# Near position bias in bf16 by four 64-column matmuls, with other slots for VectorE's work

**Profile.** The page is one execution under the profiler, slowest core; times in us unless marked ns, Lnnn a source line. Parts: engine busy times, 40 slices in busy tenths (PEclk is TensorE's granted clock), DMA queues, the critical chain, the costliest instruction groups (busy, mean ns, idle before and its releaser), DMA issues.

```text
span 482.5 us, 10906 instructions
## 1 busy us (share of the span) xinstructions
PE 435.7 (90%) x3447; PEld 365.3 (76%) x3447; DVE 315.4 (65%) x935; ACT 248.1 (51%) x585; POOL 237.0 (49%) x321
## 2 busy tenths in 40 slices
PE   1999988989999898799999899999888999999990
PEld 0888877878999775577777677777658987888880
DVE  3776877877766583485859486856536666554772
ACT  3745543444544556255556447464665554554541
POOL 8267797655643314134454353514346468533441
PEclk9999999989999998899999899999999999999996
DMA  8981121224130101130212111110022222223522
GB/s 237 298 128 57 50 84 38 70 56 111 51 99 28 53 23 41 49 88 25 63 45 62 39 50 42 48 44 18 20 88 63 68 79 94 61 62 106 152 75 78
DMA packets 50633, 35.51 MB, mean 74 GB/s; under 512 B 5754, under 2 KB 47706, under 8 KB 50538
## 3 DMA queue, kind: packets, MB, share of 16 engines
q1 hardware_dynamic: 45140, 23.90, 19.8%
q0 software_dynamic: 4784, 10.54, 6.4%
q10 hardware_dynamic: 656, 0.40, 0.4%
HBM read 15.37 MB, written 13.01 MB: 59 GB/s over the span
## 4 chain that ended last, share of the span: by engine, by line
PE 56%; DVE 7%; issue 7%; ACT 5%; POOL 4%; DMA 4%; ACTq 1%; SPq 1%; POOLq 0%; DVEq 0%
PE bank L1490 7%; PE bank L1483 5%; PE bank L1587 5%; PE bank L1626 4%; PE bank L1472 4%; PE bank L1611 4%; PE bank L1473 4%; PE bank L1474 4%; PE bank L1590 3%; PE bank L1591 3%; POOL yp L538 2%; PE bank L1614 2%; PE bank L1615 2%; DMA qk_rows<-wd 2%; PE bank L1462 2%
## 5 line engine op out<-in xcount | busy, mean ns | idle before, releaser
L538 POOL DMA_INDIRECT yp<-scr,dest x77 | 76.4, 992 | 85.0 <-ACT scr L770 64.0
L1263 DVE TENSOR_REDUCE nm<-bank 128x2 f32<-128x512 f32 x128 | 84.1, 685 | 39.9 <-PE bank L1591 38.0
L877 ACT ACTIVATE stage<-bank 128x512 f32<-128x512 f32 x128 | 74.1, 596 | 70.0 <-PE bank L1615 64.0
L1490 PE MATMUL bank<-wd,scr 128*128 (+1 forms) x462 | 64.9, 277 | 1.3 <-ACT scr L763 1.3
L1472 PE MATMUL bank<-wu,xbT 128*128 x154 | 62.3, 405 | 2.1 <-DVE xbT L1129 1.8
L1137 DVE COPY scr<-bank 128x256 f32<-128x256 f32 x77 | 32.5, 423 | 46.0 <-PE bank L1483 45.5
L1490 PEld LDWEIGHTS bank<-wd,scr 128*128 128x128 f32 (+1 forms) x462 | 60.6, 192 | 1.8 <-issue 1.7
L1587 PE MATMUL bank<-qk_rows 126*128 126x256 bf16 x256 | 51.3, 283 | 3.5 <-DMA qk_rows<-lev 3.2
L1611 PE MATMUL bank<-qk_rows 128*128 128x256 bf16 x256 | 50.3, 279 | 4.2 <-DMA qk_rows<-wd 3.4
L1474 PE MATMUL bank<-wu,xbT 128*128 x154 | 50.0, 325 | 0.0
L1473 PE MATMUL bank<-wu,xbT 128*128 x154 | 50.0, 324 | 0.0
(11 more groups left out here) (218 smaller groups left out, 951.8 us busy)
## 6 DMA issues: line engine op xcount, KB each, us to landing
qk_rows<-lev SPq DMA_DIRECT2D x96, 64.0 KB
scr<-xs SPq DMA_DIRECT2D x77, 64.5 KB, 1.8
stage<-yp SPq DMA_DIRECT2D x8, 256.0 KB, 3.7
scr<-yp SPq DMA_DIRECT2D x6, 256.0 KB, 3.0
stage<-in_w SPq DMA_DIRECT2D x8, 176.0 KB, 4.4
stage<-in_v SPq DMA_DIRECT2D x8, 176.0 KB, 4.8
xs<-qk_rows SPq DMA_DIRECT2D x3, 451.5 KB, 11.1
yp<-scr,dest POOLq DMA_INDIRECT x77
```

The costliest lines, as they stand in the source:

```text
L538: nc.gpsimd.indirect_dma_start(out=yp[PHASE[n]][:, :], out_offset=bass.IndirectOffsetOnAxis(ap=dest[:, n:n + 1], axis=0), in_=ysb[:, n % Y ...
L877: nc.scalar.activation(probs[:, g % RING, kt, 2 * (hp % 2):2 * (hp % 2) + 2, :], psS2[(b * 16 + j) % 3][:, :].rearrange("p (h n) -> p h n" ...
L1263: nc.vector.tensor_reduce(nm[:, qt, 2 * hp:2 * hp + 2], psS1[i % 2][:, :].rearrange("p (h n) -> p h n", h=2), AX.X, ALU.max, negate=True). ...
L1490: i = nc.tensor.matmul(ph[n % len(ph)][:, 3 * P:4 * P], hTs[0:w, n % 2, k * P:(k + 1) * P], wd[0:w, bass.ds(experts[n], 1), k, :].rearrang ...
```

**Old kernel.**

| | value |
|---|---|
| time, median of 3 (lowest to highest) | 485.3 us (485.0 to 485.55) |
| profiled execution, its time / its span | 484.32 us / 482.5 us |
| PE busy | 435.7 us (90%) |
| PEld busy | 365.3 us (76%) |
| DVE / ACT / POOL busy | 315.4 / 248.1 / 237.0 us |
| 150 to 163 us (last blocks before attention) | PE busy 11.20 of 13.00 us, granted clock 1.00 |
| 190 to 220 us (attention) | PE busy 25.57 of 30.00 us, DVE 17.56, granted clock 0.92 |
| 220 to 250 us (attention) | PE busy 28.89 of 30.00 us, DVE 21.15, granted clock 1.00 |
| 310 to 340 us (attention) | PE busy 29.83 of 30.00 us, DVE 20.05, granted clock 1.00 |
| mean granted TensorE clock | 0.978 |

**Reference program.**

```python
def ffn(x):                      # 2048 rows in all: B=8, N=256, D=128; E=8 experts, top 2, F=352
    scores = softmax(x @ router_w); wk, idx = top_k(scores, 2)
    h = gelu(x @ w1[e]) * (x @ v1[e]); y = h @ w2[e]
    return sum(wk * y[idx]) + bias
def attention(x):                # 16 heads of 8
    q, k, v = split_heads(x @ qkv_w.T); q, k = rope(q), rope(k)
    diff = minimum(pos[None, :] - pos[:, None], 0)
    w = softmax(q @ k.T * SCALE + diff * slopes[:, None, None] * 8)
    return (w @ v) @ proj_w.T + proj_b
x = x + 0.5 * ffn(layernorm(x))
x = x + attention(layernorm(x))
x = x + 0.5 * ffn(layernorm(x))
```

**Patch.** The near part now covers four diagonal squares of 32 by 32 in each tile in place of the one of 128 by 128, and the far rows take in all the rest, in seven steps of 32 (`FARS`). The near bias is one bf16 tensor with its three parts in partitions 0 to 95 and zeros below; four matmuls of 64 columns (32 keys of two heads), each with its own 128 by 128 bf16 selection matrix as weights, add it. ACT's 32 `near_high` and DVE's 32 `near_low` operations are replaced by 16 DVE operations (`near_part`). The far rows are built once, go to DRAM and come back in 12 DMAs for each of the three ring buffers; those of the third buffer are issued at the beginning of attention. Pass 1 units stand in other slots, as do DVE's combine of the expert outputs and the second half of the rotation; `grow` loads and GpSimd's operations for the normalization move with them.

```diff
+NEAR = 32
+FARS = N // NEAR - 1
+ROWS_LANDED = 16 * (4 * 3 + 1)
+
+FV = N + NEAR * (FARS - 1)
+FK = NEAR * (FARS - 1)
...
-S1_SLOTS = [1, 1, 2, 2, 0, 1, 1, 2, 2, 2, 1, 1, 0, 0, 0, 0]
-S1_LATE = [0, 0, 0, 1, 1, 1, 2, 2, 2, 2, 2, 2, 1, 0, 0, 0]
+S1_SLOTS = [1, 2, 1, 2, 1, 1, 1, 2, 2, 1, 1, 1, 0, 0, 0, 0]
+S1_LATE = [0, 0, 0, 0, 0, 1, 2, 2, 2, 2, 2, 2, 2, 1, 0, 0]
...
-    return 13 if b == 1 else 12
+    return 14 if b == 1 else 12
...
-    per = [2, 2, 2, 2, 1, 1] + [2] * 11
-    return range(sum(per[:n]), sum(per[:n + 1])) if n < len(per) else range(0)
+    at = [2, 3, 4, 5, 9, 10, 11, 12, 16, 17, 18, 19, 20, 21, 22, 23]
+    return [at.index(n)] if n in at else []
...
-        near_hi = [sb(f"near_hi{i}", [P, H, P], F32R) for i in range(2)]
-        near_lo = [sb(f"near_lo{i}", [P, H, P], F32R) for i in range(2)]
+        near = [sb(f"near{i}", [P, H, NEAR], BF16) for i in range(2)]
+        near_t, near_m = sb("near_t", [P, H, NEAR]), sb("near_m", [P, H, NEAR], BF16)
+        far_rows = sb("far_rows", [H, 8, FV], BF16)
...
+                if n == 5:
+                    sp.wait_ge(far_step, 10)
+                    sp.dma_start(d_far.rearrange("k h n -> h k n"), far_rows[:, :, :]).then_inc(far_out, 16)
+                if n == 6:
+                    sp.wait_ge(zero_done, 2 * RING)
+                    for i in range(RING):
+                        sp.dma_start(ks[i][S1_ROWS:S2_ROWS, :, :], ones_rows[6:8]).then_inc(stack_landed[i], 16)
+                for i, at in ((0, 7), (1, 16)):
+                    if at <= n < at + 3:
+                        if n == 7:
+                            sp.wait_ge(far_out, 16)
+                        far_in(i, n - at)
...
+            def far_in(i, level):
+
+                for dst, at, kind in ((ks[i], FAR, level), (qs[i], FAR, 6), (qs[i], FAR + 3, 3 + level), (ks[i], FAR + 3, 7)):
+                    sp.dma_start(dst[at + level:at + level + SPREAD * (FARS - 1) + 1:SPREAD, :, :],
+                                 bass.AP(d_far.tensor, kind * H * FV, [[NEAR, FARS], [FV, H], [1, N]])
+                                 ).then_inc(stack_landed[i], 16)
...
+            def grow_in(b):
+
+                sp.wait_ge(comb[0], 4 * (b - 2))
+                sp.dma_start(grow, pairs(0, b)).then_inc(g_landed, 16)
 
             blocks(0)
             for b in range(B):
                 if b == 0:
                     sp.dma_start(grow, pairs(0, 2)).then_inc(g_landed, 16)
-                if b + 3 < B:
-                    sp.wait_ge(comb[0], 4 * (b + 1))
-                    sp.dma_start(grow, pairs(0, b + 3)).then_inc(g_landed, 16)
+                    for level in range(3):
+                        far_in(2, level)
+                if b == 0:
+                    grow_in(3)
+                if b == 1:
+                    grow_in(4)
+                if b >= 2 and b + 4 < B:
+                    grow_in(b + 4)
                 if b + 2 < B:
-                    stack(b + 2)
+                    for level in range(3):
+                        if b == 1 and level == 2:
+                            grow_in(5)
+                        for i in range(3 - level):
+                            stack_level(b + 2, level, i)
...
+                if n < 3:
+
+                    k = slice(NEAR * n, NEAR * n + NEAR)
+                    act.wait_ge(far_clean, 4)
+                    nc.scalar.activation(idn3[k, :].rearrange("p (x s) -> p x s", s=P + NEAR)[:, :, 0:NEAR],
+                                         idn[k, None, k].broadcast_to([NEAR, P // NEAR, NEAR]), copy).then_inc(idn3_done, 1)
...
-            def near_high(i, h):
-                if i == 0 and h == 0:
-                    act.wait_ge(slope_done, 1)
-                nc.scalar.activation(near_hi[i][:, h, :], dist_t_sb if i else dist_sb, ident_f, scale=slope8[:, h:h + 1]
-                                     ).then_inc(near_hi_done, 1)
...
+                if n == 4:
+                    dve.wait_ge(far_step, 8)
+                    dve.wait_ge(far_clean, 6)
+                    nc.vector.tensor_copy(far_rows[:, 0:3, FK:FK + NEAR], far_l[:, :, 0:NEAR]).then_inc(far_step, 1)
+                    nc.vector.tensor_copy(far_rows[:, 3:6, FK + NEAR:FV], far_l[:, :, NEAR:N]).then_inc(far_step, 1)
...
-            def near_low(i, h):
-                dve.wait_ge(near_hi_done, i * H + h + 1)
-                nc.vector.scalar_tensor_tensor(near_lo[i][:, h, :], dist_t_sb if i else dist_sb, slope8[:, h:h + 1],
-                                               near_hi[i][:, h, :].bitcast(F32), ALU.mult, ALU.subtract).then_inc(near_done, 1)
+            def near_part(i, step):
+
+                at = 8 * i
+                if step < 3:
+                    k = slice(NEAR * step, NEAR * step + NEAR)
+                    if step == 0:
+                        dve.wait_ge(slope_done, 1)
+                        dve.wait_ge(far_clean, 6)
+                        if i:
+                            dve.wait_ge(near_step, at)
+                    nc.vector.tensor_tensor(near_t[k], (dist_t_sb if i else dist_sb)[k, None, k].broadcast_to([NEAR, H, NEAR]),
+                                            slope8[k, :, None].broadcast_to([NEAR, H, NEAR]), ALU.mult).then_inc(near_step, 1)
+                if step == 3:
+                    dve.wait_ge(near_step, at + 3)
+                    nc.vector.tensor_copy(near[i][0:96], near_t[0:96]).then_inc(near_step, 1)
+                if step == 4:
+                    dve.wait_ge(near_step, at + 4)
+                    nc.vector.tensor_tensor(near_t[0:96], near_t[0:96], near[i][0:96], ALU.subtract).then_inc(near_step, 1)
+                if step == 5:
+                    dve.wait_ge(near_step, at + 5)
+                    nc.vector.tensor_copy(near[i][32:64], near_t[32:64]).then_inc(near_step, 1)
+                if step == 6:
+                    nc.vector.tensor_copy(near_m[64:96], near_t[64:96]).then_inc(near_step, 1)
+                if step == 7:
+                    dve.wait_ge(near_step, at + 7)
+                    nc.vector.tensor_tensor(near[i][64:96], near_t[64:96], near_m[64:96], ALU.subtract).then_inc(near_step, 1)
...
                     if s == (4 if b else 11) and b + 2 < B:
                         rotate_cos(b + 2)
-                        rotate_sin(b + 2)
+                    for half in range(2):
+                        if s == (5 + half if b else 11) and b + 2 < B:
+                            rotate_sin(b + 2, half)
                     if s == 1 and b == 0:
                         gates(0, 1, 4, slice(DT, NT))
-                    if s == 3 and b == 0:
-                        combine(0, 2)
-                    if s == 4 and b == 0:
-                        combined_stats(2)
-                    if s == 9 and b + 3 < B:
-                        combine(0, b + 3)
+
+                    if s == 3 and b < 2:
+                        combine(0, 2 * b + 2)
+                    if s == 4 and b < 2:
+                        combined_stats(2 * b + 2)
+                    if s == 9 and b == 0:
+                        combine(0, 3)
                     if s == 11 and b >= 1:
                         normalize(b, 0)
                     if s == max_slot(b) and b + 1 < B:
                         max_low(b + 1)
                     if s == 12 and b == 0:
                         normalize(b, 0)
-                    if s == (12 if b else 10) and b + 3 < B:
-                        combined_stats(b + 3)
+                    if s == 10 and b == 0:
+                        combined_stats(3)
+                    if b >= 1 and b + 4 < B:
+                        if s == (14 if b == 1 else 13):
+                            combine(0, b + 4)
+                        if s == (15 if b == 1 else 14):
+                            combined_stats(b + 4)
...
-                    pe.wait_ge(stack_landed[b % RING], (b // RING + 1) * 16 * 2 * len(PAIRS))
+                    pe.wait_ge(stack_landed[b % RING], ROWS_LANDED + (b // RING + 1) * 16 * 2 * len(PAIRS))
                     if b:
                         pe.wait_ge(ml_done, b)
                 if i == 0 and b == 0:
-                    pe.wait_ge(rows_landed, 16 * 5 * RING)
-                    pe.wait_ge(near_done, H)
-                    pe.wait_ge(idn_r_done, 1)
+                    pe.wait_ge(near_step, 8)
+                    pe.wait_ge(idn3_done, 3)
                 if i >= 2:
                     pe.wait_ge(max_found, b * 16 + i - 1)
                 o = psS1[i % 2]
@@ -1586,9 +1655,16 @@
                     h = 2 * hp + j
                     nc.tensor.matmul(o[:, j * N:(j + 1) * N], qs[b % RING][0:S1_ROWS, h, qt * P:(qt + 1) * P],
                                      ks[b % RING][0:S1_ROWS, h, :], start=(j == 0), stop=False)
-                o = o[:, :].rearrange("p (h n) -> p h n", h=2)[:, :, qt * P:(qt + 1) * P]
-                nc.tensor.matmul(o, idn_r[:, :], near_hi[0][:, 2 * hp:2 * hp + 2, :], start=False, stop=False)
```

(113 more changed lines are left out.)

33 lines of the change are left out of this document (9 added, 24 removed).

**Estimate beforehand.** The prediction took PE to set the pace in attention. From 485.3 us it took 5 us for the near matmuls and 1 us for the slots, giving 479.3 us, with a range from 473 to 487.

**After the run.** New time over old: 1.0144, so slower.

The changed kernel takes 491.92 us (median of 10 runs, 487.91 to 495.16) against 485.15 us of the kernel before in the same rounds (10 runs, 482.11 to 486.08). The ratio is 1.0144, with a 95% interval from 1.0103 to 1.0185: slower by 1.4%. Some executions of a kernel come out more than 1.5% above its fastest, at a lower granted clock, so that where a kernel's times fall apart in this way the lower ones are compared too. The profiled execution took 492.86 us, its span is 490.9 us, and the mean granted clock of TensorE fell from 0.978 to 0.962.

A forecast was written before the change was run, and what follows sets the result against it.

The forecast's parts named there:

- The near matmuls were put at 0.053 us each: Attention's near part: four 64-column matmuls take 0.21 us per unit, 0.03 us less than before, 7 us over 256 units.
- That time which PE saves in attention comes off the end nearly in full: Attention: PE sets the pace, busy 29.83 of 30 us from 310 us on, DVE only 20.05.
- The forecast of 5 us from this part: Near matmuls in attention: of 7 us saved over 256 units some falls into waits, so 5 us gained.
- That the moved slots are worth a gain of 1 us net: Attention's late pass 1 slots: most of the stacked rows' wait goes, the row maximum's wait lengthens; net 1 us gained.
- the waits of PE for the stacked rows and the row maximum: Attention: 2.43 us for the third batch's rows at about 196 us, 1.87 us for the row maximum at 217.21 us.
- That the bias set-up and the added DMAs of the far rows: Set-up between the blocks and far-row DMAs issued well before use: both worth about nothing.
- The named way to 492 us: Near matmuls at 0.07 us each, weight loads not hidden: 10 us more, about 8 on the path; slower's chance 0.17.
- The rival explanation, the clock: Not in the forecast; follow-ups' Theory B: PE's idle time in attention brings 8 half-clock stretches, not 3; no chance given.

**Why the prediction was wrong.**

The forecast was a gain of 6 us, to 479.3 us, in a range of 473 to 487; the kernel took 491.92 us. The main cause is one small part of the change: VectorE's rotation of q and k was split, its second part moved from slot 4 to slots 5 and 6 of a batch, with pass 1's row maxima in between. Made alone in the kernel before, it gives 491.34 us against 484.2 us, 7.1 us more. Undone alone in the changed kernel, it gives 484.84 us, 7.1 us less; these four runs lie in two pairs with different clocks, and by the lower pair (481.15 us) it is 10.8 us less. The rest of the change, with the rotation put back, is worth between 1 and 5 us against the kernel before (484.84 or 481.15 against 485.89 us).

- **The near matmuls were put at 0.053 us each, 0.21 us for the four and 0.03 us less for each unit: mis-sized, in the cautious direction.** The four take 0.12 us on the chain and not 0.21, so PE saves 0.12 us for each of 256 units, 31 us (256 x 0.12) and not 7. The forecast took a third of the 0.16 us from the first start of three short matmuls to the start of what follows. Of these 0.16 us, 0.10 lie between the last of the three and a float32 matmul of another kind; the three themselves start 0.04 and 0.03 us apart and take 0.07 us together on the chain. Nor was their cost the same whatever the columns: 0.02 us with 16 to 24 columns, 0.03 us with 64. The Trainium skill, in "TensorE: Matmul & The Clock Gate", section "Wait — 56ns, not 53.3ns?", gives N / 2.4 GHz and about 2.5 ns from start to start for warm matmuls; by that, an estimate is 4 x 29 = 117 ns for four matmuls of 64 columns. This trace agrees with 0.12 us, and here each of them has its own weight load, of which that section doesn't speak. The Trainium skill, in "TensorE: Matmul & The Clock Gate", section "Weight-path perf modes — Fast Weight Load (FWL) and DoubleRow", says that fast weight load is on when the number of weights is 128 and the input type is not FP32. The measured weight loads are in that order, 100 ns for the bf16 ones and 195 to 197 ns for the float32 ones of the old near bias, though other float32 loads of 128 by 128 took 140 ns; whether that mode is the reason no run here shows.

- **That time which PE saves in attention comes off the end nearly in full: wrong, and by much.** With the new near bias and all attention slots as before, the kernel took 480.16 us against 485.89 us: 5.7 us for 31 us of PE time. Two things are shown. The chain of waits of the kernel before held only 320 of the 512 near matmuls, so that at most 19 us of the 31 could come off it. And other chains ran just behind it: PE was busy for 29.83 of the 30 us from 310 us on before and for 24.99 us with the saving; from 160 to 370 us its part of the chain fell from 127.3 to 81.9 us, while DVE's rose from 17.2 to 45.6 us and that of SP's queue from 6.6 to 15.9 us. How much the lower clock took of the rest is open: the one execution at the clock of the kernel before (0.978) was 8.2 us faster than that kernel's. A busy share of nearly all of a stretch says what bounds it now, not by how much the next bound is lower. The forecast of 5 us from this part came out nearly right only because the two errors cancel.

- **That the moved slots are worth a gain of 1 us net: wrong, and this is the step that decided the sign.** The forecast looked only at the waits of PE for the stacked rows and the row maximum; the first came back as a wait of 2.77 us for the load behind those rows, the second stayed at 1.87 us. The new slots in the kernel before, with nothing else, cost 8.2 us (494.08 against 485.89 us), and the rotation is nearly all of it (7.1 us). The forecast did not follow the rotation's result through the other engines: DVE's rotation feeds GpSimd's split, that feeds ACT's copy of the first level, and ACT takes its instructions in order, with the exponentials and a copy for PE's projection behind that one. Between the start of the rotation and GpSimd's start lie 2.3 us before and 4.1 us with the rotation moved, and 3.6 to 4.8 us in five batches of the changed kernel; with the rotation moved the chain leaves PE for 4.3 us (309.87 to 314.21 us), and that batch takes 1.5 us longer (25.9 against 24.4 us). In the changed kernel, putting the rotation back takes 11.0 us out of attention (188.2 to 177.2 us from the first batch's row maximum to the last's). ACT's wait for that step over attention rose from 4.1 us to 14.5 us by the move alone, and is 18.2 us in the changed kernel.

- **That the bias set-up and the added DMAs of the far rows, issued well before their use, cost nothing: true for the set-up, open for what queues behind the DMAs.** Attention begins 1.9 us earlier than before. But twelve of the DMAs hold SP's queue for 9.2 us at the beginning of attention, on the chain of waits, and a load of expert outputs behind them made DVE wait for 3.5 us. With them issued between the last blocks the kernel took 491.85 us, no gain, with a spread of 11 us; in the profiled execution attention was 4.2 us shorter and began 3.2 us later. This stays open.

- **The remaining slots.** From the rotation put back alone (0.998 of the kernel before, or 0.990 by its lower pair of runs) to everything put back (0.989) between nothing and 0.9% is gained, at most 4 to 5 us; with the combine put back too it is 0.994. In the second batch DVE waits 13.4 us for the expert outputs, whose load is now queued behind the third batch's rows; with the combine back its longest such wait is 1.4 us. What that is worth, and what the pass 1 slots are, is within the runs' scatter and isn't settled.

- **The named way to 492 us was right in its time and wrong in its reason.** It wanted 0.07 us for each near matmul; they take 0.03.

- **The rival explanation, the clock, doesn't carry the loss, but isn't excluded as a part of it.** The changed kernel's mean granted clock is 0.962 and that of the kernel before 0.978, which looks like a cause. But the rotation moved alone costs 7.1 us at unchanged clocks (0.977 to 0.988 in both kernels), and with the rotation and the combine put back the profiled execution took 482.27 us at 0.964, against 492.86 us of the changed kernel at 0.962. Within one kernel, though, executions with a lower clock are longer: the changed one took from 487.91 us at 0.968 to 495.16 us at 0.951. Whether the lower clock adds time there or only follows the idle time of PE, and how much of the 11.8 us between the changed kernel and the one with all slots back it makes (the slots alone cost 8.2 us at the old clock), no run separates.

**What to carry to other kernels.**

Where each engine takes its instructions in order from hand-chosen slots, moving an operation of an engine that isn't the bottleneck is to be costed by its consumers, link by link, up to the next instruction of the bottleneck; here 1.8 us more between two links, in five batches, cost 7 us. Before counting on a saving of the bottleneck engine, ask how much of that work stands on the chain of waits, and which chain comes second: here 31 us less of PE work gave 5.7 us. And the cost of a short matmul is read from the chain, or from the starts of equal matmuls in a row, not up to the start of a matmul of another kind.

**What the runs showed of the hardware.**

A 64-column bf16 matmul with its own 128 by 128 weights costs 0.03 us on the chain at the full clock of 2.4 GHz, although its weight load is shown with 100 ns: these loads overlap one another and the matmuls. The ranks' ones (they number the rows that go to each expert) with 16 to 24 columns cost 0.02 us. Where the changed kernel's granted clock was low (mean 0.66 from 237 to 242 us, so partly at 1.2 GHz), the chain has the four near matmuls with 0.21 us, at 239.83 us, in place of 0.12. With PE idle more, the mean clock fell (0.962 with PE busy for 85% of the span, 0.978 with 90%); within one kernel the executions with the lower clock were also the longer ones (487.91 us at 0.968, 495.16 us at 0.951). What the clock costs by itself no run measured.
